# Deeper buffers for attention weights, a float32 output projection for the last two tiles, and a new order of the work

## The diff under test

- probs gets seven buffers and probsT six, in place of five each. VectorE makes the probsT copy of every sixteenth unit (four of 64), ScalarE the rest.
- The last two tiles' attention output is projected in plain float32 straight from featsT, without high and low parts; the bias goes in by a one-row product. It lands in score banks psS2 and psS0, where the statistics and the residual read it, without the copy to attn.
- Their picked features are multiplied and summed by VectorE in four instructions a tile; GpSimd does no pick product and VectorE no separate sum for them.
- output_scale is multiplied into the table ahead of time; the last variance takes one dependent instruction less; GpSimd makes the last layernorm's factors and the chosen values of tiles 6 to 15; the output rows take the place of x_in.
- All lists of slots are new. The unread transposes are 9 in place of 18 at the start and none in place of 15 ahead of the first q.

```diff
@@ -44,54 +44,55 @@
 WARM_LAST = (14, 8)
 WARM_FROM = NU + 8
 NS, NR = 3, 4
-NP = 5
+NP, NPT = 7, 6
 
 
 FILLING = ("o", "yt", "key", "oht", "ga")
+LATE_BANKS = {-2: 2, -1: 0}
...
-    {"feats": 0, "feats_low": 1, "o": 2, "stats": 4, "residual": 5, "x1_stats": 7, "yn": 10, "yt": 10, "key": 13,
-     "oht": 18, "ga": 19, "picked": 18, "later": 23, "extremes": 25},
-    {"feats": 0, "feats_low": 1, "o": 3, "stats": 4, "residual": 4, "x1_stats": 7, "yn": 9, "yt": 9, "key": 10,
-     "oht": 13, "ga": 18, "picked": 21, "later": 25, "extremes": 26},
-    {"feats": 0, "feats_low": 0, "o": 1, "stats": 3, "residual": 5, "x1_stats": 6, "yn": 14, "yt": 14, "key": 18,
-     "oht": 20, "ga": 22, "picked": 23, "later": 25, "extremes": 24},
...
+    {"feats": 0, "feats_low": 0, "o": 2, "stats": 4, "residual": 5, "x1_stats": 7, "yn": 10, "yt": 15, "key": 18,
+     "oht": 19, "ga": 30, "picked": 29, "later": 42, "extremes": 37},
+    {"feats": -4, "feats_low": -4, "o": 2, "stats": 3, "residual": 5, "x1_stats": 10, "yn": 16, "yt": 18,
+     "key": 23, "oht": 32, "ga": 34, "picked": 32, "later": 37, "extremes": 35},
+    {"feats": -3, "feats_low": -3, "o": 1, "stats": 2, "residual": 5, "x1_stats": 8, "yn": 24, "yt": 28,
+     "key": 29, "oht": 30, "ga": 35, "picked": 31, "later": 41, "extremes": 42},
 ]
 PREPS = [
-    {"xt0": -10, "xt1": -8, "q0": -6, "k0": -6, "q1": -5, "k1": 0, "va": -3, "vb": 0},
-    {"xt0": -13, "xt1": -11, "q0": -9, "k0": -7, "q1": -5, "k1": -3, "va": -5, "vb": -3},
-    {"xt0": -16, "xt1": -15, "q0": -13, "k0": -8, "q1": -7, "k1": -4, "va": -5, "vb": -4},
-    {"xt0": -15, "xt1": -13, "q0": -11, "k0": -10, "q1": -10, "k1": -6, "va": -8, "vb": -6},
+    {"xt0": -11, "xt1": -10, "q0": -9, "k0": -4, "q1": -3, "k1": -1, "va": 0, "vb": 0},
+    {"xt0": -12, "xt1": -11, "q0": -6, "k0": -6, "q1": -6, "k1": -3, "va": -8, "vb": -8},
+    {"xt0": -16, "xt1": -15, "q0": -14, "k0": -9, "q1": -7, "k1": -3, "va": -2, "vb": 0},
+    {"xt0": -15, "xt1": -14, "q0": -12, "k0": -12, "q1": -5, "k1": -5, "va": -12, "vb": -11},
 ]
 X_STEPS = [
-    [-19, -19, -14, -13],
-    [-18, -15, -14, -14],
-    [-21, -20, -18, -18],
-    [-25, -21, -18, -16],
+    [-24, -22, -16, -15],
+    [-24, -18, -13, -13],
+    [-20, -20, -19, -17],
+    [-29, -23, -19, -19],
 ]
 RECIP = 2
 HEADS, SPREAD, LAST_SPREAD = 1, 5, 3
-START = {"low_q": -11, "low_k": -11, "low_v": -7, "low_o": 7, "high_v": -17, "biases": -12, "table": 1,
-         "route_signs": -3, "slope_signs": -1, "route": 9, "high_o": 1}
+START = {"low_q": -12, "low_k": -12, "low_v": -9, "low_o": 9, "high_v": -15, "biases": -11, "table": 1,
+         "route_signs": -5, "slope_signs": 0, "route": 8, "high_o": 3}
 UNIT = {"score": (0, 0, 2, 2), "max": (0, 1, 2, 3), "exp": (0, 2, 2, 4),
         "turn": (3, 5, 5, 7), "weigh": (6, 6, 8, 8)}
-FIRST_UNIT = {"score": (0, 0, 2, 2), "max": (0, 0, 2, 4), "exp": (2, 2, 2, 4),
-              "turn": (3, 4, 7, 7), "weigh": (8, 8, 8, 8)}
-WARM_UP = 18
-WARM_BETWEEN = 15
+FIRST_UNIT = {"score": (0, 0, 2, 2), "max": (0, 0, 2, 3), "exp": (2, 2, 2, 4),
+              "turn": (3, 5, 7, 7), "weigh": (8, 8, 8, 8)}
+WARM_UP = 9
+WARM_BETWEEN = 0
 
 
 def slot_of(stage, g):
@@ -130,10 +131,14 @@
     return max(at, post_slot(name, j - 1)) if j else at
 
 
+def late_product(name, j):
+    return name == "o" and j >= N_GROUPS - LAST_FEW
+
+
 def all_fills():
 
     fills = [(UB * b + at, name, b) for b in range(NB) for name, at in PREPS[b].items()]
-    fills += [(post_slot(name, j), name, j) for j in range(len(GROUPS)) for name in FILLING]
+    fills += [(post_slot(name, j), name, j) for j in range(N_GROUPS) for name in FILLING if not late_product(name, j)]
     return sorted(fills, key=lambda f: f[0])
 
 
 
     steps = [(heads_slot(n), "heads", n) for n in range(NT)]
     steps += [(H * n + H - 1 + RECIP, "recip", n) for n in range(NT)]
+    steps += [(post_slot("o", j), "late_o", j) for j in range(N_GROUPS) if late_product("o", j)]
     for name in ("feats", "feats_low", "stats", "residual", "x1_stats", "yn", "picked", "later", "extremes"):
         steps += [(post_slot(name, j), name, j) for j in range(N_GROUPS)]
 
 def on_dve(g):
 
-    return False
+    return g % 16 in (9,)
 
 
 def sandwich(nc, x, wq, bq, wk, bk, wv, bv, wo, bo, gamma, beta, bases, slopes, oscale, consts, out):
@@ -225,7 +231,7 @@
         k_hi, k_lo = sb("k_hi", [P, 2, KC, SEQ], F32R), sb("k_lo", [P, 2, KC, SEQ], F32R)
         V = sb("V", [P, 2, T, F])
         probs = sb("probs", [P, NP, SEQ])
-        probsT = sb("probsT", [P, NP, SEQ])
+        probsT = sb("probsT", [P, NPT, SEQ])
...
@@ -290,7 +297,7 @@
         shift = sb("shift", [P, NT])
         c1 = sb("c1", [P, NT])
         c0 = sb("c0", [P, NT])
-        rows_b = sb("rows_b", [P, NT, F])
+        rows_b = x_in
         xs1 = sb("xs1", [P, NT, DS])
         spread1 = sb("spread1", [P, NT])
         base1 = sb("base1", [P, NT])
@@ -470,6 +479,8 @@
 
             def pick_features(j):
                 n, size = GROUPS[j]
+                if j >= N_GROUPS - LAST_FEW:
+                    return
                 pool.wait_ge(onehot_ready, j + 1)
                 if j >= 2:
                     pool.wait_ge(nsl_ready, j - 1)
@@ -494,6 +505,7 @@
             def split_table():
 
                 pool.wait_ge(table_loaded, 16 * 5)
+                chain(pool.tensor_scalar(table[:, TG:TGA], table[:, TG:TGA], table[:, TGA:TGA + 1], None, ALU.mult))
                 chain(pool.tensor_copy(table_b[0][:], table[:]))
                 chain(pool.tensor_tensor(table_rest[:], table[:], table_b[0][:], ALU.subtract))
                 chain(pool.tensor_copy(table_b[1][:], table_rest[:]))
@@ -522,11 +534,21 @@
             later_scales(GROUPS[-N_LATE][0], NT - GROUPS[-N_LATE][0], N_GROUPS - 1)
 
             pool.wait_ge(var3_ready, 1)
-            for n0, size in PARTS:
-                r = slice(n0, n0 + size)
-                pool.tensor_tensor(r3[:, r], s2[:, r], mhalf[:, r], ALU.pow).then_inc(r3_ready, 1)
+            first, second = (slice(n0, n0 + size) for n0, size in PARTS)
+            pool.tensor_tensor(r3[:, first], s2[:, first], mhalf[:, first], ALU.pow).then_inc(r3_ready, 1)
+            chain(pool.tensor_tensor(r3[:, second], s2[:, second], mhalf[:, second], ALU.pow))
+            pool.tensor_tensor(c1[:, second], r1[:, second], r3[:, second], ALU.mult)
+            chain(pool.tensor_tensor(c0[:, second], ym[:, second], r3[:, second], ALU.mult))
+            pool.tensor_scalar(c1[:, second], c1[:, second], 1.0, None, ALU.add)
+            pool.tensor_tensor(c0[:, second], c0[:, second], shift[:, second], ALU.subtract).then_inc(c_second_ready, 1)
+            pool.wait_ge(moved_ready, 1)
+            later = PARTS[1][1]
+            chain(pool.tensor_tensor(moved[:, second, :], moved[:, second, :],
+                                     r3[:, second].unsqueeze(2).broadcast_to([P, later, DS]), ALU.mult))
+            pool.tensor_tensor(chosen[:, second, :], chosen[:, second, :], moved[:, second, :],
+                               ALU.add).then_inc(chosen_ready, 1)
             for i in ROWS_BY_POOL:
-                pool.wait_ge(c_ready, 1 if 2 * i + 2 <= PARTS[0][1] else 2)
+                pool.wait_ge(c_second_ready, 1)
                 for n in (2 * i, 2 * i + 1):
                     pool.tensor_scalar(rows_b[:, n, :], x1[:, n, :], c1[:, n:n + 1], c0[:, n:n + 1],
                                        ALU.mult, ALU.add).then_inc(rows_pool, 1)
@@ -559,6 +581,8 @@
 
             def feats_high(j):
                 n, size = GROUPS[j]
+                if j >= N_GROUPS - LAST_FEW:
+                    return
                 if j >= 1:
                     await_fill("o", j - 1)
                 act.wait_ge(feats_ready, n + size)
 
             def copy_turned(g):
                 act.wait_ge(turned, g + 1)
-                if g >= NP:
-                    act.wait_ge(pv_done, g - NP + 1)
-                act.copy(probsT[:, g % NP, :], psX[bank_of("turn", g)][:]).then_inc(turned_act, 1)
+                if g >= NPT:
+                    act.wait_ge(pv_done, g - NPT + 1)
+                act.copy(probsT[:, g % NPT, :], psX[bank_of("turn", g)][:]).then_inc(turned_act, 1)
 
             act.dma_start(ident, consts[:, 0:P]).then_inc(ident_loaded, 16)
 
@@ -668,7 +692,7 @@
                         high_part(name[-1])
 
             for k, (n0, size) in enumerate(PARTS):
-                act.wait_ge(c_ready, k + 1)
+                act.wait_ge((c_ready, c_second_ready)[k], 1)
                 for n in (n for n in range(n0, n0 + size) if n // 2 not in ROWS_BY_POOL + ROWS_BY_DVE):
                     act.activation(rows_b[:, n, :], x1[:, n, :], ACT.Identity, bias=c0[:, n:n + 1],
@@ -759,16 +783,27 @@
                 dve.wait_ge(spread_copied, n + 1)
                 j, at = next((j, n - n0) for j, (n0, size) in enumerate(GROUPS) if n0 <= n < n0 + size)
                 if at == 0 and j >= 1:
-                    dve.wait_ge(featsT_ready, j)
```

(113 more changed lines are left out.)

## What the kernel has to compute

```python
# attention, on xn = layernorm(x)
q, k, v = xn @ Wq + bq, xn @ Wk + bk, xn @ Wv + bv        # reshaped to (B, 4, S, 64)
weights = softmax(einsum('bdst', q, k) / 2)
x = x + layernorm(einsum('bdsh', weights, v) @ Wo + bo)
# routed spline, on y = layernorm(x), normalised once more inside: xf = ln(y) * gamma + beta
scores   = sign(xf) @ signatures                          # best cluster, then best tile in it
x_slice  = xf at the 4 dims of the chosen tile            # per token
mn, mx   = min and max of x_slice over all tokens of that tile
u        = clip((x_slice - mn) / (mx - mn + 1e-8), 0, 1 - 1e-6)
gi       = int(u * 16)
delta    = (bases[tile, j, gi] + slopes[tile, j, gi] * (u * 16 - gi)) * output_scale[tile]
x = x + layernorm(y + delta placed at those 4 dims)
```

## The kernel as it stood

| | |
|---|---|
| time, median of 3 runs (range) | 214.32 us (213.6 to 215.59) |
| profiled execution: its own time, its span | 213.36 us, 211.5 us |
| TensorE busy in the span | 177.3 us (84%) |
| VectorE, ScalarE, GpSimd busy | 159.3, 135.9, 76.5 us |
| chain that ended last, by engine | PE 60%, DVE 23%, issue 5%, POOL 4%, ACT 4% |
| copies probsT by ScalarE | 64, 593 ns mean |
| pick products on GpSimd (L477) | 16, 655 ns mean |
| sums of picks on VectorE (L833) | 9, 981 ns mean |
| TensorE's granted clock | 1.00 from 0 to 190 us, 0.50 from 195 us |

### One profiled run, no edit

How to read it: one execution, slowest core, us unless ns; L and a number is a source line. 1 busy time by engine, 2 the same in 40 slices (tenths; PEclk the granted TensorE clock), 3 DMA queues, 4 the chain that set the end, 5 groups by cost and what they waited for, 6 DMA issues and landing times.

```text
span 211.5 us, 4606 instructions
## 1 busy us (share of the span) xinstructions
PE 177.3 (84%) x1571; PEld 141.0 (67%) x1571; DVE 159.3 (75%) x430; ACT 135.9 (64%) x320; POOL 76.5 (36%) x192
## 2 busy tenths in 40 slices
PE   2998799999999999999999999999999957971000
PEld 2986467887877878687788877867878745650000
DVE  3849865577847987676897869787789668978795
ACT  2535596755977584988857598889779643410083
POOL 1304200120001524013570748243656665183270
PEclk9999999999999999999999999999999999999555
DMA  6744000000000000000000000000000000000018
GB/s 208 181 134 167 0 2 0 5 0 3 0 0 3 0 3 0 3 3 0 5 0 0 3 0 3 2 2 3 0 3 0 2 5 0 0 5 0 0 69 328
DMA packets 5319, 6.02 MB, mean 28 GB/s; under 512 B 2096, under 2 KB 3632, under 8 KB 5296
## 3 DMA queue, kind: packets, MB, share of 16 engines
q1 hardware_dynamic: 5152, 5.66, 8.1%
q10 hardware_dynamic: 144, 0.07, 0.1%
HBM read 3.63 MB, written 2.10 MB: 27 GB/s over the span
## 4 chain that ended last, share of the span: by engine, by line
PE 60%; DVE 23%; issue 5%; POOL 4%; ACT 4%; DMA 1%; DVEq 0%; ACTq 0%; POOLq 0%
PE psV L1199 11%; PE psS L1167 11%; PE psX L1184 10%; PE psX L1079 4%; PE psX L1080 3%; PE psX L1083 3%; PE psX L1067 3%; PE psX L1068 3%; PE psX L1069 3%; DVE nmax L743 3%; DVE rows_b L1014 2%; DVE G L951 2%; PE psV L1104 2%; PE psX L1120 2%; DMA x_in<-in_L_attn_x 1%
## 5 line engine op out<-in xcount | busy, mean ns | idle before, releaser
L743 DVE TENSOR_REDUCE nmax<-psS 128x1 f32<-128x512 f32 x64 | 43.2, 683 | 24.3 <-PE psS L1167 24.2
L617 ACT ACTIVATE probs<-psS,nmax 128x512 f32<-128x512 f32 x64 | 44.2, 696 | 14.4 <-DVE nmax L743 14.3
L624 ACT COPY probsT<-psX 128x512 f32<-128x512 f32 x64 | 34.5, 593 | 6.1 <-PE psX L1184 5.4
L1199 PE MATMUL psV<-probsT,V 128*64 128x128 f32 x512 | 34.8, 278 | 0.7 <-ACT probsT L624 0.4
L1199 PEld LDWEIGHTS psV<-probsT,V 128*64 128x64 f32 x512 | 27.4, 136 | 11.5 <-issue 6.1
L1184 PE MATMUL psX<-cst,probs 128*128 128x128 f32 x256 | 34.3, 276 | 0.0
L1184 PEld LDWEIGHTS psX<-cst,probs 128*128 128x128 f32 x256 | 28.1, 140 | 3.0 <-issue 2.1
L487 POOL COPY rwide<-rrec 128x256 f32<-128x256 f32 x16 | 6.9, 428 | 45.0 <-DVE rrec L754 45.0
L1230 PE MATMUL psS<-cst 128*128 128x128 f32 x96 | 14.9, 299 | 4.1 <-DMA cst<-in_shape_constants 4.1
L1167 PE MATMUL psS<-k_lo,q_hi 64*128 64x512 f32 x64 | 16.2, 495 | 1.9 <-ACT probs L617 1.9
L477 POOL TENSOR_TENSOR pick<-yn,onehot 128x256 f32<-128x256 f32 x16 | 10.2, 655 | 16.9 <-DVE onehot L826 16.9
(11 more groups left out here) (170 smaller groups left out, 424.7 us busy)
## 6 DMA issues: line engine op xcount, KB each, us to landing
out_dram<-rows_b SPq DMA_DIRECT2D x8, 256.0 KB, 2.1
x_in<-in_L_attn_x SPq DMA_DIRECT2D x3, 512.0 KB, 3.4
x_in<-in_L_attn_x SPq DMA_DIRECT2D x2, 256.0 KB, 3.3
wq<-in_L_attn_Wq SPq DMA_DIRECT2D x1, 256.0 KB, 3.7
wk<-in_L_attn_Wk SPq DMA_DIRECT2D x1, 256.0 KB, 4.0
wv<-in_L_attn_Wv SPq DMA_DIRECT2D x1, 256.0 KB, 3.7
wo<-in_L_attn_Wo SPq DMA_DIRECT2D x1, 256.0 KB, 4.4
bv_rows<-in_L_attn_bv SPq DMA_DIRECT2D x1, 128.0 KB, 3.6
```

The source lines that it names most:

```text
L617: act.activation(probs[:, g % NP, :], psS[g % NS][:], ACT.Exp, bias=nmax[:, g % 8:g % 8 + 1], scale=1.0, accum_out=rsum[:, n % 4, h:h + 1] ...
L624: act.copy(probsT[:, g % NP, :], psX[bank_of("turn", g)][:]).then_inc(turned_act, 1)
L743: dve.tensor_reduce(nmax[:, g % 8:g % 8 + 1], psS[g % NS][:], AX.X, ALU.max, negate=True).then_inc(max_ready, 1)
L1199: ins = pe.matmul(psV[DH * i:DH * i + DH, m * P:(m + 1) * P], V[:, b % 2, k, cols], probsT[:, (g + i) % NP, k * P:(k + 1) * P], start=(k = ...
```

## On the chip

Change in run time: -0.83%.

The changed kernel takes 212.23 us (median of 17 runs, 211.97 to 213.62), the kernel before 213.91 us beside it (17 runs, 213.33 to 215.71): the ratio is 0.9917, 95% interval 0.9892 to 0.9941. It is 1.7 us faster; 4.3 us were forecast. The measured 212.23 us lies inside the stated range, but the gain is well under half of the forecast one.

A forecast was written before the change was run, and what follows sets the result against it. TensorE was taken to bound from about 30 to 165 us, VectorE and handing over between engines after the last scores; 1.0 + 1.2 + 1.8 + 0.3 = 4.3 us, so 214.3 - 4.3 = 210.0 us, range 205.0 to 214.2 us.

The forecast's parts named there:

- 1 us forecast for buffers and moved copies: Middle: added buffers and four moved copies only close small gaps hidden by the modelled ends; 1 us allowed over 135 us.
- The argument that buffers take no work from TensorE: Middle, where TensorE is busy 29.71 of 30 us: added buffers and moved copies take no work from it.
- 1.2 us gained in the forecast: Start: fewer unread transposes before q and V's projection no longer ahead of the first scores; 1.2 us estimated.
- The first: Start: 15 unread transposes taking 1.80 us before the first q product go away, part of which would pass in waiting.
- The second step: Start: V's projection no longer stands ahead of the first scores at 15.92 us; part of the 1.2 us.
- 1.8 us forecast: After the last scores: low part, wait and copy go, 1.38 us a tile, 2.76 us for two; 1.8 us counted.
- 0.3 us gained in the forecast: Tail: scale multiplication and one dependent step go, GpSimd's slower factors delay the rows it makes itself; 0.3 us counted.
- The other side: Middle: new order puts VectorE's copies and picks ahead of row maxima, TensorE waits for exponentials; 217.5 us, slower chance 0.10.

## Review

### Why the prediction had the right sign and far too large a gain

**Main cause of what was measured.** The new order of the work carries the gain. With all new work but the old order the kernel took 214.58 us, ratio 1.0016 (0.9993 to 1.004) to the kernel before; with the new order 212.23 us, ratio 0.9917 (0.9892 to 0.9941). In the traces that is 142.13 against 140.66 us from the first to the last scores, and 31.40 against 30.61 us for the last groups of tiles; the whole span was 211.5 us before, 212.2 us with the new work in the old order, and 210.4 us with both. In the new order two parts of the new work were taken back, and the gain stayed: with five buffers each the ratio was 0.9926, with the last factors on VectorE 0.9915. The float32 projection, the picks, the moved copies and the scaled table were not taken back in it, and the new order was never run with the old work, so whether it gains by itself or only together with them is not shown. The order acts as a whole: with only the list of finished tiles' work new the kernel took 215.61 us, with only the lists of the next batch's preparation and the start new 215.98 us, both slower than before. Which single placement in the middle gains is not shown; TensorE's visible idle time there falls by only 0.33 us of the 1.50 us. The 1.50 us also need an execution in which TensorE's clock does not fall: in two kernels with the same lists whose profiled executions had a fall, the middle took 142.2 us, as long as before.

**Middle: 1 us forecast for buffers and moved copies, 1.50 us measured, for another reason.** That the size was near is luck; the mechanism was wrong. With five buffers each again the kernel took 212.36 us, and the time from the first to the 28th pair of scores was 123.23 us either way. The trace of before had said so: TensorE was busy 29.71 of 30 us in the middle, and no wait for a free buffer shows in it. The waits ahead of ScalarE's exponentials, which fill probs, are all for row maxima (14.3 us in total), and those ahead of its copies to probsT all for the transposes they copy (5.4 us). The argument that buffers take no work from TensorE was right and should have led to zero for them; the order, which decides how well TensorE's work meets that of ScalarE and VectorE, got no term of its own.

**Start: 1.2 us gained in the forecast, 0.57 us lost to the first scores.** Two steps failed. The first counted the 15 transposes whose result nobody reads as pure time on the path. Without them the first q product starts at 9.33 us in place of 10.22, but TensorE then does the first products at 0.43 us each in place of 0.23 us, half the rate. All five traces without these transposes begin q so, and none of the four with them: what the engine does before a product sets how fast the product runs. How long it lasts differs: in the changed kernel's trace to about 12.5 us, in two executions of the same start to about 10.6 us, and there the loss is 0.3 us in place of 0.57. With the transposes put back, q started at 11.03 us, and the kernel took 212.44 us, which can't be told from 212.23. The Trainium skill, TensorE: Matmul & The Clock Gate, "What's actually happening", has the array at 1.2 GHz until it has been busy for a while and at 2.4 GHz then; the spacings of 0.43 and 0.23 us for 512 columns agree with the two levels. The column of the granted clock reads 1.00 over both starts. The same page, "Seeing it yourself", warns that recorded clock events were seen to be unreliable on trn2; here the spacing of equal products is the better witness.

The second step took V's projection as gone from the path to the first scores. It is, but the second half of k's projection took its place: 1.52 us of V before (14.40 to 15.92 us), 1.45 us of k now (15.04 to 16.49 us). And the first scores need the low part of the first half of k, which VectorE makes only at 15.30 us, in place of 14.04, because the next batch's statistics stand ahead of it. In two traces in which the products were fast early, TensorE waited 0.66 and 0.71 us for it, and the scores came at 16.26 and 16.21 us, still later than the 15.92 us of before. No run moved these statistics alone.

**Last groups: 1.8 us forecast, 0.53 us measured.** The forecast took 1.38 us a tile for the low part, its wait and the copy, and let two thirds of it through. The work did go: in the old order VectorE had 1.36 us less to do in this stage. But it also idled 1.62 us more, because the float32 projection of tile 14, with 8 unread transposes (1.10 us), a bias of 0.69 us and 1.13 us of products, became a single long piece that VectorE waited 2.26 us for. The stage was 31.40 us, 0.26 us longer than before. Only the new order, which puts that projection ahead of the last product with V, shortens the stage; with it put behind that product again the stage was 32.47 us and the kernel took 214.03 us. The step that failed is that saved durations were summed, where the stage is a queue on VectorE that waits on new partners. The four pick instructions take 0.84 us a tile, from 181.19 to 182.03 us, against 0.63 us for the one sum of before, so they give part of it back, as forecast.

**Tail: 0.3 us gained in the forecast, 0.36 us lost.** The shorter chain to the variance gave 0.40 us, about as counted. GpSimd making the factors of tiles 6 to 15 goes with 0.76 us more behind it, and the forecast had the mechanism but let it delay only the rows that GpSimd makes. ScalarE's eight last rows need the same factors: it waited 1.31 us for them, and 0.22 us with the factors on VectorE again, where the stage was 12.06 us in place of 12.66 us (11.90 us before). So 0.60 of the 0.76 us are the factors, and 0.16 us stay open. The time of that kernel, 211.88 us with a ratio of 0.9915, is too coarse to show it.

**The other side.** The way named for a slower kernel, an order that lets TensorE wait for exponentials, did not happen in the changed kernel (1.6 us of such waits between first and last scores, 1.9 us before). In part it did in a relative of it: with the new preparation lists and the old list for finished tiles the kernel took 215.98 us, TensorE idled 5.66 us in this stretch in place of 4.00, and 2.6 us were waits for exponentials. In sum the forecast terms 1.0 + 1.2 + 1.8 + 0.3 = 4.3 us stood against 1.50 - 0.57 + 0.53 + 0.40 - 0.76 = 1.10 us in the traces and 1.68 us in the medians. The two traces are single executions; about 0.3 us of the difference is the changed kernel's slow start in the one profiled.

### What to carry to other kernels

Count a buffer as worth nothing unless the trace shows a wait for a free one, and give the order of a software pipeline a term of its own: here two lists that were each slower alone were faster together. Ask of every item that is moved off a path what moves into its place, as k did here for V. In a stage where one engine is a queue, saved work is only gained if the partner that it now waits for has room ahead of it. When work moves to an idle engine, look for everyone who reads its result, not only for that engine's own next step.

### What the runs showed of the hardware that was not expected

- **TensorE's granted clock can fall behind a short idle time in mid-kernel, in some executions and not in others.** In the new order TensorE waits for the head normalisation of VectorE. In the profiled execution with five buffers it stood idle from about 140.4 to 141.75 us and the clock read 0.50 between 144 and 146 us, its lower level of 1.2 GHz; in that of the changed kernel the same idle time was there and the clock stayed at 1.00. Six traces have this wait of 1.34 us at this place: the clock fell in three of them (five buffers, last factors on VectorE, new list for finished tiles alone) and not in the other three. The execution with five buffers lost 1.6 us by the shift of the score pairs (0.28 us ahead of the changed kernel at the 28th pair, 1.29 us behind at the last).

```profile
141.75 1.09 PE L1266 MATMUL psV<-probsT,V 128*64 128x128 f32 x16 [1.34 <-DVE featsT L790]
```
```profile
142.03 1.09 PE L1266 MATMUL psV<-probsT,V 128*64 128x128 f32 x16 [1.34 <-DVE featsT L790]
```

- **Small GpSimd instructions took about three times as long beside VectorE's predicated copies.** In the changed kernel three instructions over 10 columns, started at 201.08, 201.59 and 202.33 us, took 0.54, 0.65 and 0.58 us while VectorE ran three copies with two tensor inputs from 200.86 to 202.82 us, and the one behind them 0.20 us. The Trainium skill, SBUF — State Buffer, "SBUF: two separate sides", says that a VectorE instruction with two SBUF inputs and a GpSimd instruction that reads SBUF share one pair of ports, held by one of them for the whole instruction. The trace agrees: the three end at 201.62, 202.24 and 202.91 us, each close behind the end of a copy, if the three copies are taken as equally long (an estimate from the row below). No run took the copies away to show it by itself.

```profile
200.86 1.96 DVE L1072 COPY_PREDICATED x_in<-onehot,chosen 128x512 f32<-128x512 uint16 x3
```
